# Products of the identity in TensorE's waits and light steps of an attention's apply

**Trace summary.** The page is one execution under the profiler, slowest core; times in us unless marked ns, Lnnn a source line. Parts: engine busy times, 40 slices in busy tenths (PEclk is TensorE's granted clock), DMA queues, the critical chain, the costliest instruction groups (busy, mean ns, idle before and its releaser), DMA issues. The chain is left out here.

```text
span 903.4 us, 15503 instructions; the slowest of 8 cores (895.9 to 903.4 us)
## 1 busy us (share of the span) xinstructions
PE 800.5 (89%) x5678; PEld 469.0 (52%) x5678; DVE 494.1 (55%) x963; ACT 428.5 (47%) x892; POOL 198.8 (22%) x394
## 2 busy tenths in 40 slices
PE   7998999999989999898788888999988898679886
PEld 5554643333344444444454556666565666546663
DVE  4657488888444688876677734133454215341521
ACT  1221358888855667762166773211518011670540
POOL 1003365665250001000476520020010001001000
PEclk9999999999985799999989999999999997689996
DMA  7500000000000000000520000211070505000000
GB/s 195 125 1 1 0 2 3 2 1 2 2 0 1 1 1 1 1 2 1 175 82 2 2 1 26 114 61 33 1 242 14 155 0 164 0 1 1 0 1 15
DMA packets 10440, 32.32 MB, mean 36 GB/s; under 512 B 2816, under 2 KB 6432, under 8 KB 9728
## 3 DMA queue, kind: packets, MB, share of 16 engines
q1 hardware_dynamic: 9792, 29.87, 10.7%
q10 hardware_dynamic: 576, 1.48, 0.6%
HBM read 31.02 MB, written 0.33 MB: 35 GB/s over the span
## 5 line engine op out<-in xcount | busy, mean ns | idle before, releaser
L1750 DVE TENSOR_REDUCE max_all<-units 128x4 f32<-128x1024 f32 (+1 forms) x120 | 144.0, 1200 | 26.0 <-PE units L1584 13.9
L1720 ACT ACTIVATE l0s_statistics_E<-units,scalars 128x512 f32<-128x512 f32 x160 | 105.2, 690 | 20.4 <-PE units L1601 19.3
L2060 ACT ACTIVATE l0s_apply_E<-units,scalars 128x1024 f32<-128x1024 f32 x80 | 87.8, 1115 | 31.8 <-PE units L1950 31.4
L2148 DVE TENSOR_SCALAR l0s_apply_E_int<-l0s_apply_E 128x1024 bf16<-128x1024 f32 x80 | 57.3, 717 | 38.6 <-ACT l0s_apply_E L2060 37.5
L1601 PE MATMUL units<-l0s_statistics_shifted,arena 32*128 32x256 bf16 x320 | 59.5, 271 | 9.0 <-ACT l0s_statistics_E L1720 8.9
L1720 ACT ACTIVATE l0c_statistics_E<-units,scalars 120x512 f32<-120x512 f32 x80 | 50.5, 685 | 23.9 <-PE units L1598 23.8
L1200 PE MATMUL units<-l0s_wqkv_sb,project_turned 128*128 128x320 f32 x192 | 59.2, 451 | 1.8 <-DVE project_turned L1032 1.4
L1614 PE MATMUL units<-l0s_statistics_E,l0s_statistics_ones 128*32 128x256 f32 x640 | 50.9, 391 | 0.7 <-ACT l0s_statistics_E L1720 0.4
L1200 PEld LDWEIGHTS units<-l0s_wqkv_sb,project_turned 128*128 128x128 f32 x192 | 35.1, 193 | 21.3 <-issue 7.8
L538 ACT ACTIVATE arena<-units,l_bias 128x104 f32<-128x104 f32 (+2 forms) x112 | 36.6, 379 | 14.4 <-DVE l_bias L595 14.4
L1978 PE MATMUL units<-l0s_apply_E_int,l0s_apply_V 128*32 128x256 bf16 x320 | 35.0, 303 | 6.8 <-DVE l0s_apply_oT L2092 3.6
(11 more groups left out here) (407 smaller groups left out, 1622.0 us busy)
## 6 DMA issues: line engine op xcount, KB each, us to landing
arena<-in_l0f_w SPq DMA_DIRECT2D x1, 3840.0 KB, 15.1
weights<-in_l1f_w SPq DMA_DIRECT2D x1, 3840.0 KB, 15.1
x_sb<-in_x SPq DMA_DIRECT2D x1, 1600.0 KB, 12.6
arena<-in_l0f_w SPq DMA_DIRECT2D x1, 1600.0 KB, 18.3
weights<-in_l1f_w SPq DMA_DIRECT2D x1, 1600.0 KB, 18.3
arena<-in_l_wo SPq DMA_DIRECT2D x1, 1600.0 KB, 9.6
l0s_wqkv_sb<-in_l0s_wqkv ACTq DMA_DIRECT2D x3, 480.0 KB, 8.8
x_sb<-in_x SPq DMA_DIRECT2D x3, 320.0 KB, 5.2
```

What stands on the lines that cost most here:

```text
L1720: nc.scalar.activation(E[0:key_parts, m % E_UNITS, 0:cols], exp_bank(m)[0:key_parts, 0:cols], ACT.Exp, scale=S[0:key_parts, SCORE:SCORE + ...
L1750: nc.vector.tensor_reduce(G.max_all[:, i * HALVES:(i + 1) * HALVES, AT_ONCE * p:AT_ONCE * (p + 1)] .rearrange("p t h -> p h t"), scores_of ...
L2060: nc.scalar.activation(E[0:kk, n % BUFFERS], unit(n)[0:kk, :, 0:KT * N], ACT.Exp, scale=S[0:kk, SCORE:SCORE + 1]).then_inc(exp_ready.sem, 1)
L2148: nc.vector.tensor_scalar(E_int[0:kk, n % BUFFERS].rearrange("p a n -> p (a n)"), E[0:kk, n % BUFFERS].rearrange("p a n -> p (a n)"), MAGI ...
```

**Timings so far.**

| | before |
|---|---|
| median of 3 executions | 909.48 us (904.61, 909.48, 929.97) |
| profiled execution | 905.74 us, span 903.4 us |
| TensorE (PE) busy | 800.5 us, 89% |
| VectorE (DVE) busy | 494.1 us, 55% |
| ScalarE (ACT) busy | 428.5 us, 47% |
| GpSimd (POOL) busy | 198.8 us, 22% |
| mean granted clock of the cores | 0.936 to 0.949 |

**Reference program.**

```python
def fq_zero(x, bits=W_BITS):
    levels = 2.0 ** bits - 1.0
    delta = jnp.maximum(jnp.max(x), 1e-08) / levels
    q = jnp.clip(jnp.round(x / delta), 0.0, levels) * delta
    return x + jax.lax.stop_gradient(q - x)

def attention(x, ctx, Wq, Wk, Wv, Wo, bo, heads):
    q, k, v = fq_sym(x @ Wq), fq_sym(ctx @ Wk), fq_sym(ctx @ Wv)
    ...
    scores = jnp.einsum('bhnd,bhmd->bhnm', q, k) * dh ** (-0.5)
    w = fq_zero(jax.nn.softmax(scores, axis=-1))
    out = jnp.einsum('bhnm,bhmd->bhnd', w, v)
    return out.transpose(0, 2, 1, 3).reshape(b, n, c) @ Wo + bo

x = x + attention(layer_norm(x, ln1_g, ln1_b), layer_norm(x, ln1_g, ln1_b), Wq1, Wk1, Wv1, Wo1, bo1, heads)
x = x + attention(layer_norm(x, ln2_g, ln2_b), ctx, Wq2, Wk2, Wv2, Wo2, bo2, heads)
```

**Modification.** It adds products of the identity, all 128x128 in float32 and read by nobody: eight in the wait for the first split logarithms, three behind the first turned queries, five ahead of the first batch's turned normed rows, three in each step of the first two batches that has no side work or only turned queries (in batch 0 the steps with no side work take `WARM_LATENT`, now four for two). `WARM_LATENT` holds for the cross attention's apply as well. One product shows as two matmuls (x2) in the profile.

```diff
-WARM_REDUCED, WARM_MISSING, WARM_LATENT = 7, 3, 2
+WARM_REDUCED, WARM_MISSING, WARM_LATENT = 7, 3, 4
+WARM_SHIFTS, WARM_TURN, WARM_TURNED_NORM, WARM_LIGHT = 8, 3, 5, 3
...
                     banks.wait_free(pe, m)
+                    if (i, kind, c) == (0, "xT", 0):
+                        for _ in range(WARM_TURNED_NORM):
+                            nc.tensor.matmul(banks[m][:, 0:128], G.ident[:, :], G.ident[:, :], start=True, stop=True)
...
                         context(n, G.psum[:, 2048 + n * 512:2560 + n * 512]).then_inc(context_ready, 1)
+                    P.warm_bank(pe, 0, WARM_SHIFTS)
                 else:
                     P.warm_bank(pe, 0, WARM_SHARED)
                 pe.wait_ge(*shifts_ready.at(0, 1))
                 bank_use(0, "q", 0)
+                if own_kv:
+                    P.warm_bank(pe, 0, WARM_TURN)
...
                     if p not in USES and i == 0:
                         warm(WARM_LATENT)
+                    elif own_kv and i < 2 and (p not in USES or USES[p][0][0] == "q"):
+                        warm(WARM_LIGHT)
```

**Predicted.** The prediction took TensorE at half clock to bound the kernel where the change acts; 9 plus 2 us won, less close to 3 lost, gave 8 us off about 907: 899 us, range 890 to 911.

**Outcome.** Change in run time: -0.53%.

The kernel with the change takes 900.41 us, median of 6 executions (898.53 to 901.62), against 905.6 us before (6 executions). The ratio is 0.9947, 95% interval 0.993 to 0.9965: a gain of 4.8 us (0.53% of 905.6) that is clear of the noise, and little over half of the 8 us that were forecast. (Ratios leave out executions in which one die was disturbed; medians do not.)

What follows compares the result with a forecast made beforehand.

Steps and rivals of the forecast that it cites:

- the 8 us that were forecast: Whole kernel: 9 us and 2 us won in the self attention's apply, close to 3 us lost in the cross attention's.
- The mechanism: Self attention's apply: empty waits precede TensorE's half-clock stretches, about 262 to 294 and 304 to 314 us; the change fills them.
- That each stretch follows from the wait ahead of it: Self attention's apply: waits of 1.99 and 0.69 us precede the first low-clock stretch, 1.24 us the second.
- The cost of the fillings in the waits: Self attention's waits: eight products near 2 us fit the first, three about fit the second (0.1 to 0.2 over), five the third.
- The gain of the self attention's two stretches: Self attention's apply at full instead of half clock, less added products: 9 us won in the first stretch, 2 in the second.
- the 9: First stretch: 31 us of work becomes 15.5, 19 more products add about 5, ScalarE waits give back 1.5: 9 us won.
- the 2: Second stretch: 9.9 us of work becomes 4.9; nine light products and the five's overrun take near 3: 2 us won.
- The loss in the cross attention: Cross attention's apply: two more products in six steps, 12 in all, at clock 0.93 with TensorE busy: close to 3 us lost.
- the sum's silence about the rest of the phase: Self attention's apply from the third batch on: clock stays full through waits of 0.3 to 0.7 us; no loss counted there.

**Why the prediction was right in direction and too high in size.**

**The mechanism held.** The prediction said that TensorE's clock stands at half from 262 to 294 and from 304 to 314 us, in the self attention's apply, because of the empty waits ahead of each stretch, and that filling them keeps it up. The kernel gained 4.8 us, and the main cause is shown: the filled waits take both stretches away. With the change the clock is 1.00 there in all eight cores. With the products in the waits alone the kernel took 897.5 us (0.990 of before), with those in the steps alone 920.1 us (1.015). The self attention's apply without any fall of the clock takes 166.8 us where 176.4 us was usual before, and 175.9 us in the slowest core with the change where the slowest before took 179.4.

**That each stretch follows from the wait ahead of it was too simple.** With only the 1.99 us wait filled the kernel took 904.8 us, as before: five of eight cores fell to half clock for 27 us behind waits of 0.69 and 1.59 us, and three with waits of 0.69 and 0.34 us did not. Whether the three products behind the first turned queries help by filling the 0.69 us, or because VectorE's rounding then went ahead of a GpSimd cast in every core and the 1.59 us did not arise, no run separates. And a fall is not certain: with all waits empty and the steps filled, three of eight cores had the clock back almost at once (0.95 from 262 to 294 us). The Trainium skill, TensorE: Matmul & The Clock Gate, section "The HAM clock gate (the 'warmup' mystery)", says that the clock gate judges activity in windows that run free of the kernel, so that the moment of a change differs from run to run. The trace agrees that the moment differs: with only the 1.99 us wait filled the five falls began 3.2 to 4.4 us behind the first scores. That such windows are why cores with the same waits come out with and without a fall is not shown here.

**The cost of the fillings in the waits was right.** It was put near nothing. The eight products end with 0.21 us of the wait still idle, the first scores come 1.09 us behind the turned queries in both kernels, and the five take 1.22 us of a 1.24 us wait.

**The gain of the self attention's two stretches was put at 9 + 2 = 11 us.** Up to the first scores of the fourth batch, core 2 with the change takes 53.3 us from its first scores (314.74 - 261.47) and core 5 before took 62.7 (325.73 - 263.01): 9.4 us. The term was 1.6 us too large. Up to the products that turn the first normed rows it is 7.8 us (304.12 - 263.01 against 294.82 - 261.47) for the 9, behind them 1.7 for the 2. The prediction halved all of TensorE's work, though the pair of rows it read had three products shrink from 1.65 to 0.94 us only; whether that makes the difference is not tested. It counted nine added products behind the normed rows where the program has three; the 28 in all are right.

**The loss in the cross attention was put at 3 us.** Its apply takes 19.2 us with a dip of the clock and 17.7 without, against 16.9 and 15.6 with two products a step: 2.3 and 2.1 us, for nothing. So without further falls the sum would be about 7 us for 8. With only these 12 products taken out the kernel took 894.6 us (0.988).

**The step that failed is the sum's silence about the rest of the phase.** It took the clock for safe from the third batch on, behind waits of 0.3 to 0.7 us. That was misread: the core that it read stood at a clock of 0.66 from 399 to 404 and from 416 to 421 us before the change. With the change the clock fell for 17 us in three of eight cores behind the last step, where waits of 1.02, 0.80 and 1.27 us stand in both kernels: there the phase took 175.9 us for 166.8 to 168.4, some 7.5 us, and two of these cores are the slowest. With these waits filled as well the clock stayed at 1.00 there in all cores and the kernel took 895.9 us. Seven of eight cores also have one short dip between 330 and 395 us, at the same small waits that every batch has, which costs 1.6 us (168.4 against 166.8); before, no core had one there.

The long fall is not all lost time, though. The two parts that follow, up to the end of the cross attention's apply, take 117.8 us in the cores that had it and 121.1 in those with the short dip alone, as later falls are shorter or absent there: net it costs about 4.2 us. And the slowest core without it is at 897.3 us, 1.3 below the slowest. That the fall took back the gain is therefore shown for these cores' phase, and only in part for the kernel's time. From the slowest core before to the slowest now, the self attention's apply gives 3.5 us, the part behind it 1.3, the cross attention's apply takes 0.8 and the rest 0.9; the other 1.6 us were won ahead of the first added product, where the two programs do not differ. The forecast of 899 us lies near 900.4 partly because the undisturbed time before was taken as 907 us and was 905.6.

**What stays open.** Removing the cross attention's products won 5.8 us where its own stage explains 2.3 and the rest of the program behind it 1.0 (in its profiled execution no core had a long fall behind the last step, which that edit cannot have caused); the filled last waits won 4.5; both together won 6.5 and not the sum. Each rests on four executions whose slowest core depends on where the clock happens to fall, and the intervals of the three (0.985 to 0.991, 0.984 to 0.993, 0.984 to 0.993) overlap. Whether the change makes the fall behind the last step likelier than it was before (two cores of eight had a short dip there) is not shown; a long one came in five of the 24 cores whose waits ahead of the two stretches were filled and these were not, and in none of the 24 whose waits ahead of the stretches were empty in whole or in part.

**What to carry to other kernels.**

When a stage at half clock follows a cluster of waits, fill all waits of the cluster, only with as much as fits them, and read the granted clock of every core: one filled wait out of three was worth nothing here, and one core out of eight sets the time. Filler in a step in which TensorE already goes from one thing to the next is a plain cost; count it by the step's length, here 1.08 to 1.52 us for two products more. After a fix, look for where the clock falls next, and in every core before calling a stretch safe: the last waits of the same phase had been there all along, with two short dips in two cores.

**What the runs showed of the hardware that was not expected.**

- A busy TensorE can stay at half clock: with the waits empty and the steps filled, one core was busy 32.00 of 32 us at 0.50 and low for 41 us, while three cores of the same execution were back after 3.4 us (0.95 over the same 32 us).
- Identical waits (1.02, 0.80, 1.27 us) cost one core 6.2 us in the two groups of products behind them and another nothing.
- VectorE's rounding (128x1024, float32 to bf16) and a GpSimd cast (128x280) that start together mostly queue: 0.69 and 1.97 us or 1.95 and 1.41 us. Each pair is over after about 1.96 us, where 0.69 + 1.41 is 2.10: the later one does nearly all its work behind the earlier one. What decides which goes first is open; the records' order of start does not, as GpSimd's is 0.01 us earlier in both outcomes shown. Before the change GpSimd went first in all eight cores, with all waits filled VectorE did in all eight. The Trainium skill, GPSIMD Engine Reference, section "Specifications", says that GpSimd's interfaces to the on-chip memory are shared with VectorE and contended by its two-port modes, among others. This pair agrees that the two engines hold each other up, and shows by how much (1.26 us for VectorE, 0.56 for GpSimd); in which mode VectorE ran is not shown.
